# Attention that holds the probabilities and moves 65 columns of values a head

## The diff under test

The probabilities become the weights (98 or 77 keys by 98 or 77 tokens) and the values move, 64 columns of a head and one column of ones: three tiles of tokens by three tiles of keys, nine matmuls a head. The sums come out with tokens on partitions, two heads side by side in one bank of two, each with its denominator in column 65. VectorE takes reciprocals of these columns and multiplies by them, broadcast along the features, into rows in SBUF. TensorE transposes a pair of heads back (three transposes into one bank), and ScalarE and VectorE split the result from PSUM as before. ScalarE's copies of denominators are gone, the values are copied in one instruction a tile instead of two, and the buffers of values shrink.

```diff
-        v = [sb(f"v{p}", [P, NT, HEADS, P]) for p in range(2)]
+        v_store = [sb(f"v_store{p}", [P, DC * D]) for p in range(2)]
+        VD = HD + 1
+        v = [store[:, 0:NT * HEADS * VD].rearrange("p (t h d) -> p t h d", t=NT, h=HEADS) for store in v_store]
...
-        denoms = sb("denoms", [P, 2, SE])
-        attn = denoms
+        denoms = sb("denoms", [P, 2, NT, 2])
+        attn_rows = sb("attn_rows", [P, 2, NT, P])
...
-        PV_BANKS = [2, 3, 4]
+        PV_BANKS = [2, 3]
+        AT_BANK = 4
+        PV_STEP = VD + 1
...
+        def weighted_sums(k):
+
+            return ps[:, PV_BANKS[k % 2], 0:NT * 2 * PV_STEP].rearrange("p (t e d) -> p t e d", t=NT, e=2)
...
+                def turn_pair(i, p, k):
+
+                    pe.wait_ge(divided[p], 2 * (HP2 * i + k) + 2)
+                    if k:
+                        pe.wait_ge(aT_low[p], HP2 * i + k)
+                    for t, (at, n) in enumerate(TILES):
+                        m = pe.transpose(ps[:, AT_BANK, at:at + n], attn_rows[0:n, k % 2, t, :], ident[0:n, 0:n])
+                    m.then_inc(aT_mm[p], 1)
+
-                def queries(i, p):
+                def queries(i, p, attended=None):
...
                     for k in range(HP2):
                         columns_out(ps[:, QT_BANKS[k], 0:SE], wq, p, k).then_inc(qT_mm[p], 1)
+                        if k == 1 and attended is not None:
+                            turn_pair(*attended, HP2 - 1)
...
-                    def weighted(hd, s):
-
-                        at, n = TILES[s]
-                        pe.wait_ge(exp_done[p], NT * HEADS * i + NT * hd + s + 1)
-                        if s == 0 and hd >= 3:
-
-                            pe.wait_ge(divided[p], HEADS * i + hd - 2)
-                        m = pe.matmul(ps[:, PV_BANKS[hd % 3], 0:SE], v[p][0:n, s, hd, :], probs[0:n, hd % PROBS, s, :],
-                                      start=(s == 0), stop=(s == NT - 1))
-                        if s == NT - 1:
+                    def weighted(hd, t):
+
+                        to, rows_t = TILES[t]
+                        if t == 0:
+                            pe.wait_ge(exp_done[p], NT * HEADS * i + NT * hd + NT)
+                        if t == 0 and hd % 2 == 0 and hd >= 4:
+
+                            pe.wait_ge(divided[p], 2 * (HP2 * i + hd // 2 - 2) + 2)
+                        for s, (at, n) in enumerate(TILES):
+                            m = pe.matmul(weighted_sums(hd // 2)[0:rows_t, t, hd % 2, 0:VD],
+                                          probs[0:n, hd % PROBS, s, to:to + rows_t], v[p][0:n, s, hd, :],
+                                          start=(s == 0), stop=(s == NT - 1))
+                        if t == NT - 1:
                             m.then_inc(pv_mm[p], 1)
...
                             weighted(hd, s)
+                            if s == 1 and hd % 2 == 0 and hd:
+                                turn_pair(i, p, hd // 2 - 1)
...
+                        if last and k == HP2 - 1:
+                            turn_pair(i, p, k)
...
-                    def copy_denominators(hd):
-                        k = hd // 2
-                        if k >= 2 and hd % 2 == 0:
-
-                            act.wait_ge(aT_low[p], HP2 * i + k - 1)
-                        act.wait_ge(pv_mm[p], HEADS * i + hd + 1)
-                        nc.scalar.copy(denoms[half(hd), k % 2, :], ps[other(hd), PV_BANKS[hd % 3], 0:SE])\
-                            .then_inc(denoms_ready[p], 1)
-
                     def high_of_pair(k):
-                        act.wait_ge(divided[p], HEADS * i + 2 * k + 2)
-                        nc.scalar.copy(xT[p][:, 0, k, 0:S], attn[:, k % 2, 0:S]).then_inc(aT_high[p], 1)
+                        act.wait_ge(aT_mm[p], HP2 * i + k + 1)
+                        nc.scalar.copy(xT[p][:, 0, k, 0:S], ps[:, AT_BANK, 0:S]).then_inc(aT_high[p], 1)
...
-                            src = ps[0:n, V_BANKS[t], :].rearrange("p (k e d) -> p k e d", e=2, d=HD)
-                            dst = v[p][0:n, t, :, :].rearrange("p (k e) (f d) -> p k e f d", e=2, f=2)
-                            mine.done(dve.tensor_copy(dst[:, :, 0, 0, :], src[:, :, 0, :]))
-                            dve.tensor_copy(dst[:, :, 1, 1, :], src[:, :, 1, :]).then_inc(v_copied[p], 1)
+                            dve.tensor_copy(v[p][0:n, t, :, 0:HD],
+                                            ps[0:n, V_BANKS[t], :].rearrange("p (h d) -> p h d", d=HD)).then_inc(v_copied[p], 1)
...
                         for k in range(HP2):
-                            dve.wait_ge(denoms_ready[p], HEADS * i + 2 * k + 2)
-                            mine.done(dve.reciprocal(denoms[:, k % 2, :], denoms[:, k % 2, :]))
+                            dve.wait_ge(pv_mm[p], HEADS * i + 2 * k + 2)
+                            if k >= 2:
+                                dve.wait_ge(aT_mm[p], HP2 * i + k - 1)
+                            for n, tiles in ((TILES[0][1], slice(0, 2)), (TILES[2][1], slice(2, 3))):
+                                mine.done(dve.reciprocal(denoms[0:n, k % 2, tiles, :], weighted_sums(k)[0:n, tiles, :, HD]))
                             mine.settle()
-                            for hd in (2 * k, 2 * k + 1):
-                                dve.tensor_tensor(attn[half(hd), k % 2, :], ps[half(hd), PV_BANKS[hd % 3], 0:SE],
-                                                  denoms[half(hd), k % 2, :], ALU.mult).then_inc(divided[p], 1)
+                            for n, tiles in ((TILES[0][1], slice(0, 2)), (TILES[2][1], slice(2, 3))):
+                                sums = weighted_sums(k)[0:n, tiles, :, 0:HD]
+                                dve.tensor_tensor(attn_rows[0:n, k % 2, tiles, :].rearrange("p t (e d) -> p t e d", e=2), sums,
+                                                  denoms[0:n, k % 2, tiles, :].unsqueeze(3).to_broadcast(list(sums.shape)),
+                                                  ALU.mult).then_inc(divided[p], 1)
```

More of the change, by code:

```diff
@@ L31 @@
 W2_BY_TENSOR = 2*P
-DVE_PER_UNIT = 32
+DVE_PER_UNIT = 33
 class Chain:
@@ L161, in prepare_and_attend @@
         raw_tok, raw_proj = staged(probs, "a b c", KC), staged(probs, "a b c", DC)
-        raw_q, raw_gate = staged(v[1], "a b c", DC), staged(v[1], "a b c", DC)
-        raw_v = staged(v[0], "a b c", DC)
+        raw_q = raw_gate = v_store[1][:].rearrange("p (c d) -> p c d", c=DC)
+        raw_v = v_store[0][:].rearrange("p (c d) -> p c d", c=DC)
         merged = rows[1]
-        tv_gain, tv_bias = (t[0:E].rearrange("p a b -> p (a b)")[:, 0:D] for t in (denoms, squared))
+        tv_gain, tv_bias = (t[0:E].rearrange(names)[:, 0:D]
+                            for t, names in ((attn_rows, "p k a b -> p (k a b)"), (squared, "p a b -> p (a b)")))
         TOK0, TOK1, Q, PROJ, GATE, V = range(6)
@@ L184, in prepare_and_attend @@
         x1T_high, x1T_low, aT_high, aT_low = pair("x1T_high"), pair("x1T_low"), pair("aT_high"), pair("aT_low")
+        aT_mm = pair("aT_mm")
         x2T_high, x2T_low = pair("x2T_high"), pair("x2T_low")
@@ L187, in prepare_and_attend @@
         scales, queries_split, exp_done = pair("scales"), pair("queries_split"), pair("exp_done")
-        denoms_ready, divided, biased, h2_biased, gate_done = (
-            pair("denoms_ready"), pair("divided"), pair("biased"), pair("h2_biased"), pair("gate_done"))
+        divided, biased, h2_biased, gate_done = pair("divided"), pair("biased"), pair("h2_biased"), pair("gate_done")
         first_dve, unit_dve = sem("first_dve"), pair("unit_dve")
@@ L333, in _ @@
                 pool.wait_ge(v_low, 1)
-                nc.gpsimd.memset(v[0][:], 1.0).then_inc(init, 1)
+                nc.gpsimd.memset(v_store[0][:], 1.0).then_inc(init, 1)
                 pool.wait_ge(rows_ld, ROWS)
@@ L338, in _ @@
                 pool.wait_ge(w_low, GATE + 1)
-                nc.gpsimd.memset(v[1][:], 1.0).then_inc(init, 1)
+                nc.gpsimd.memset(v_store[1][:], 1.0).then_inc(init, 1)
                 begin(0, 1)
@@ L512, in unit @@
                     if has_next:
-                        queries(j, o)
+                        queries(j, o, (i, p))
                     project(i, p)
@@ L613, in attend @@
                             exponentials(i, p, hd, (s,))
-                            if hd and s == 2:
-                                copy_denominators(hd - 1)
                             if hd >= 4 and hd % 2 == 0 and s == 0:
@@ L621, in attend @@
                                 high_part(*following, x1T_mm, x1T_high, X1T_BANKS, (s,))
-                    copy_denominators(HEADS - 1)
                     high_of_pair(HP2 - 2)
@@ L808, in low_of_pair @@
                             dve.wait_ge(aT_high[p], HP2 * i + k + 1)
-                            dve.tensor_tensor(xT[p][:, 1, k, 0:S], attn[:, k % 2, 0:S], xT[p][:, 0, k, 0:S].bitcast(F32),
```

(12 more changed lines are left out.)

## What the kernel has to compute

```python
qkv = x @ W_qkv                      # x: layer norm of h
qkv = qkv.reshape(b, t, HD, 2, H)    # HD 64, H 8
q = jnp.transpose(qkv[:, :, :, 0, :], (0, 3, 1, 2))
v = jnp.transpose(qkv[:, :, :, 1, :], (0, 3, 1, 2))
score = -(qsq[..., :, None] + qsq[..., None, :] - 2.0 * jnp.einsum('bhtd,bhsd->bhts', q, q))
attn = jax.nn.softmax(ALPHA * score * scale, axis=-1)
out = jnp.einsum('bhts,bhsd->bhtd', attn, v)
out = jnp.transpose(out, (0, 2, 1, 3)).reshape(b, t, dim)
return out @ W_proj + b_proj
...
W1m = W1 + jnp.einsum('be,efd->bfd', g, tv_W1)
W2m = W2 + jnp.einsum('be,edf->bdf', g, tv_W2)
h = jax.nn.relu(jnp.einsum('bsd,bfd->bsf', x, W1m) + b1m[:, None, :])
out = jnp.einsum('bsf,bdf->bsd', h, W2m) + b2m[:, None, :]
```

## The kernel as it stood

| | |
|---|---|
| time, median of 3 runs | 822.48 us (818.43 to 877.76) |
| time of the profiled execution | 818.78 us |
| span of its slowest core | 817.0 us (the eight: 808.9 to 817.0) |
| TensorE busy | 759.5 us, 93% of the span |
| VectorE busy | 533.0 us, 65% |
| ScalarE busy | 472.1 us, 58% |
| TensorE busy in 170 to 200 us | 29.87 of 30.00 us, granted clock 1.00 |
| reciprocals of denominators, 128x274 | 16 of 1866 ns |
| copies of denominators, 64x274 | 32, median 384 ns |
| divisions, 64x274 | 32, median 441 ns |

### Its profile

How to read it: one execution, slowest core, us unless ns; L and a number is a source line. 1 busy time by engine, 2 the same in 40 slices (tenths; PEclk the granted TensorE clock), 3 DMA queues, 4 the chain that set the end, 5 groups by cost and what they waited for, 6 DMA issues and landing times.

```text
span 817.0 us, 13110 instructions; the slowest of 8 cores (808.9 to 817.0 us)
## 1 busy us (share of the span) xinstructions
PE 759.5 (93%) x4736; PEld 703.9 (86%) x4736; DVE 533.0 (65%) x929; ACT 472.1 (58%) x1071; POOL 331.3 (41%) x261
## 2 busy tenths in 40 slices
PE   4788999999999979999999999999999999999990
PEld 2477878878878768999999999999999999999990
DVE  2585673683672533445887787788778878877648
ACT  3445634643755611455766767676767677676452
POOL 0312210310100010265666656566666666566305
PEclk9898999999999975579999999999999999999995
DMA  8700002002006007165535643654465366444103
GB/s 225 215 1 1 1 28 94 1 5 87 1 1 242 18 28 244 63 200 178 183 119 189 199 163 110 223 183 142 145 206 177 111 203 191 161 141 133 52 4 110
DMA packets 25218, 97.54 MB, mean 119 GB/s; under 512 B 3250, under 2 KB 3378, under 8 KB 21826
## 3 DMA queue, kind: packets, MB, share of 16 engines
q1 hardware_dynamic: 25154, 96.71, 37.2%
HBM read 89.98 MB, written 6.72 MB: 118 GB/s over the span
## 4 chain that ended last, share of the span: by engine, by line
PE 59%; DVE 2%; ACT 1%; issue 0%; DVEq 0%
PE ps L1120 23%; PE ps L1134 23%; PE ps L1155 12%; PE ps L1153 1%; PE ps L1179 0%; DVE out_stats L1466 0%; DVE tv_pool L1476 0%; DVE tv L1483 0%; PE ps L1171 0%; ACT sums L1249 0%; DVE products L1490 0%; ACT tv_pool L1237 0%; PE ps L1088 0%; DVE tv L1490 0%; DVE shifts L1461 0%
## 5 line engine op out<-in xcount | busy, mean ns | idle before, releaser
L1334 POOL TENSOR_TENSOR sums<-sums,products 128x512 f32<-128x512 f32 x210 | 269.5, 1301 | 197.1 <-ACT products L1278 189.8
L1120 PE MATMUL ps<-gates,tv 128*128 128x64 f32 x1536 | 194.3, 284 | 0.0
L1120 PEld LDWEIGHTS ps<-gates,tv 128*128 128x128 f32 x1536 | 193.6, 204 | 0.1
L1278 ACT ACTIVATE products<-tv_pool,pool_gates 128x256 f32<-128x256 f32 x420 | 186.7, 501 | 0.3 <-POOL sums L1334 0.3
L1208 ACT CAST w<-ps 128x512 fp32r<-128x512 f32 x98 | 74.4, 759 | 110.9 <-DVE ps L1395 109.2
L1155 PE MATMUL ps<-hid,w 128*128 128x274 f32 x768 | 113.7, 295 | 0.0
L1155 PEld LDWEIGHTS ps<-hid,w 128*128 128x128 f32 x768 | 103.7, 191 | 0.0
L1401 DVE TENSOR_TENSOR w<-ps,w 128x512 fp32r<-128x512 f32 x98 | 80.2, 819 | 34.8 <-ACT w L1208 34.8
L1134 PE MATMUL ps<-x,w 128*128 128x274 f32 x384 | 98.4, 408 | 0.0
L1134 PE MATMUL ps<-xT,w 128*128 128x274 f32 x384 | 98.3, 405 | 0.0
L1134 PEld LDWEIGHTS ps<-xT,w 128*128 128x128 f32 x384 | 92.6, 329 | 0.0
(11 more groups left out here) (165 smaller groups left out, 942.1 us busy)
## 6 DMA issues: line engine op xcount, KB each, us to landing
tv<-tv_W SPq DMA_DIRECT2D x90, 512.0 KB, 5.4
tv_pool<-tv_W_pool SPq DMA_DIRECT2D x16, 1024.0 KB, 6.0
base<-shared_W SPq DMA_DIRECT2D x16, 512.0 KB, 5.3
raw_patches<-x SPq DMA_DIRECT2D x4, 588.0 KB, 5.8
x_scratch<-xT SPq DMA_DIRECT2D x2, 1096.0 KB, 6.2
x<-x_scratch SPq DMA_DIRECT2D x2, 1096.0 KB, 12.5
v<-w_qkv SPq DMA_DIRECT2D x2, 1024.0 KB, 15.0
tv<-tv_W SPq DMA_DIRECT2D x1, 2048.0 KB, 11.8
```

What stands on the lines that cost most here:

```text
L1120: m = pe.matmul(ps[:, merge_bank(c, k), n * width:(n + 1) * width], lhs, gates[:].rearrange("p f b -> p (f b)"), start=True, stop=True)
L1278: nc.scalar.activation(products[:, n // 2 % PRODUCTS, k], tv_pool[tc % 2][:, e], ACT.Copy, scale=pool_gates[:, 2 * pair + k, e:e + 1]).the ...
L1334: nc.gpsimd.tensor_tensor(total, total, products[:, m % PRODUCTS], ALU.add).then_inc(pooled, 1)
```

## On the chip

Change in run time: +2.3%.

The changed kernel takes 839.46 us, median of 9 runs, beside 820.91 us of the kernel before (10 runs): a ratio of 1.0232, 95% interval 1.021 to 1.0254. It is slower by some 18.5 us. In some executions of either kernel the cores of one die show a lower granted clock and the time is longer (up to 902.80 us); such runs are in the medians, but every ratio compares the others alone. The profiled execution took 837.32 us; these are its cores, span and mean granted clock (the view of all cores, five of eight rows).

A forecast was written before the change was run, and what follows sets the result against it. TensorE was taken to bound the kernel where the change acts; records +9.6 us, transposes +4.4, division wait -3.0, smaller savings about -1 and new waits +1 gave about +11, taken as +9: 829 us, 8 in 10 between 814 and 840.

The forecast's parts named there:

- TensorE is the bound, and VectorE's and ScalarE's relief brings next to nothing: Attention: TensorE's matmuls leave few gaps; VectorE's reciprocals and ScalarE's copies cost it mostly 3.0 us of idle time.
- Short fp32 records do not get cheap with their columns; at 95 ns each, +0.30 us a head: Weighted sums: 18 records at an estimated 95 ns take 1.71 us a head against 1.41, +9.6 us over 32 heads.
- The transposes add 0.275 us for three: Transposes back after the weighted sums: 12 such took 1.10 us, so 48 add +4.4 us.
- In sum +9 us: Whole kernel: terms sum to about +11 us at most, taken as +9 since 77-weight-column records should be cheaper.
- The other side, that only columns count: Weighted sums: weights load behind moving columns, 780 passes replace 1096 a step, -13 us; kernel about 809 us.
- The step that failed: Weighted sums: 1.71 us a head against 1.41, from profile rows, applied over 32 heads as +9.6 us.

The follow-up runs named there:

- run 24: Not a follow-up run: part of "TensorE has run 24 records of 2 columns", work just before the first image's attention; no kernel or time of its own.

## Looking back

### Why the prediction missed the size

The main cause of the measured slowdown is TensorE's clock in the first image's attention. There the granted clock is 0.50 (the lower of its two levels, 1.2 GHz) when the attention begins, in all cores of both kernels; just before, TensorE has run 24 records of 2 columns and has waited, 2.3 us in all on the slowest core of the changed kernel. Moving 274 columns behind each weight load, the kernel before is back at 2.4 GHz within the first head and needs 28.6 to 29.6 us. Moving 65 columns, the changed kernel stays at 1.2 GHz for 44 us and more in seven of eight cores and needs 46.5 to 47.9 us there; in the eighth the clock came back after 13.7 us, for a reason that is not shown, and it needs 32.6 us. Three measurements show the cause. With 24 dense matmuls ahead of that attention the changed kernel took 823.18 us in place of 839.46. With 130 columns in place of 65 in every other head of that image, and nothing else changed, it took 823.98 us. And the kernel before, at 821.13 us in the 25 runs beside these, took 851.39 us with 42 two-column matmuls put into that image's attention, at half clock up to the end of its last head.

- **TensorE is the bound, and VectorE's and ScalarE's relief brings next to nothing.** Right. VectorE shed 31 us of work, the wait for divisions ahead of the weighted sums went from 3.0 us to nothing, and the kernel got slower.
- **Short fp32 records do not get cheap with their columns; at 95 ns each, +0.30 us a head.** The direction was right, the size too large: a head takes 2.71 us at full clock against 2.53, +0.18 us. With 0.125 us for each of the nine score matmuls, which start 0.12 to 0.13 us apart in both kernels, that leaves 88 ns for each of the 18 records, an estimate from these times. The 95 ns were put between two quotients, 92 ns (64 records of 2 columns in 5.9 us) and 119 ns (16 of 64 columns in 1.90 us). Both are too high, since they hold the end of each group's last record: at full clock such records start 87 ns apart behind 98 weight columns and 112 ns apart behind 128.
- **The transposes add 0.275 us for three.** Measured 0.21 us. The time of 1.10 us for twelve, from which this came, again holds the end of the last one; the next instruction started 0.9 us after the first.
- **In sum +9 us.** With dense matmuls ahead of the first attention in both kernels, so that both run it at or near full clock, the change costs 2.75 us (823.18 against 820.43). The sum of the work was some three times too large. The starts of the records in the second image of core 6 give the parts of an image: +1.2 us in the steps of scores and sums, +0.8 us for four groups of transposes, -0.8 us in steps that had run over 0.84 us before, and -0.1 us in the last head, +1.1 us in sum.
- **The other side, that only columns count and the kernel gains over 10 us.** It did not come: at full clock an attention takes 28.3 us against 27.3.
- **The step that failed: all rows were read as if at full clock, and their sum was multiplied by all 32 heads.** The eight heads of the first image begin at half clock. That the kernel before climbs out of it could be read in its trace (0.79, 0.87 and 1.00 in the three windows of 10 us from 60 us on, core 6); that this climb hangs on what the attention runs was not asked. The forecast of 829 us had no term for it, and in the measured 839.46 us it is some 16 us: 18.5 us less the 2.75 us of the work. The range of 814 to 840 us held the time, but by luck: its work term was too large and its clock term was missing.

The Trainium skill, "TensorE: Matmul & The Clock Gate", section "What's actually happening", states that the throttled clock is the default and that activity releases it. The wide heads and the dense matmuls agree with that: with the wide heads the clock went from 0.50 to 1.00, and with the dense matmuls it stayed at 1.00. But a busy share of 10.00 of 10.00 us, window after window, went with 0.50 in the changed kernel, so a full row of TensorE in the profile is no sign by itself that the clock will come back.

### What to carry to other kernels

Before an exchange of operands makes a stretch's matmuls short, see at which clock that stretch starts: a mix that holds the full clock once it has it (28.3 us here) may not be able to fetch it back (47 us). If a wait stands ahead of it, try to fill the wait with dense matmuls; here 24 of them, started 0.23 us apart at full clock and so some 5.5 us of work, gave 16.3 us back. And cost a short fp32 matmul by records with the same number of weight columns, from start to start (here 112 ns for 128 columns, 87 for 98, 69 for 77), not by its moving ones and not by a group's whole time over its count.

### What the runs showed that was not expected

The same is seen at the second phase's start, and differs from core to core. There too TensorE runs short matmuls behind 128-column loads, and in all cores of the kernel before they run at 0.50 for over 30 us. In the changed kernel two cores of eight came in at full clock and stayed there. Core 5, then core 6, by windows:

```profile
340.00:350.00 10.00, 10.00 (x75) 10.00 (x74) 8.40 (x13) 6.57 (x10) 3.68 (x4) 1.00 0.56 194
```

```profile
340.00:350.00 10.00, 10.00 (x49) 10.00 (x49) 3.67 (x6) 3.36 (x7) 0.00 (x0) 0.50 0.86 313
```

From the first merging matmul to the end core 5 took 815.9 less 330.2, 485.7 us, and core 6 499.2 us. So cores 1 and 5 lost some 18 us in the first image, won 15.1 and 17.4 us in the second phase (500.8 and 503.1 us before), and ended at 815.5 and 815.9 us, beside 808.9 and 817.0 before. With dense matmuls ahead of the first attention, three cores of the changed kernel did the same and ended at 795.9 to 803.4 us, while the slowest took 821.1 us and set the time. What decides between the two at that point was not tried.
